# A fused recurrent and mixture-of-experts block: x loaded four chunks ahead, weights in four larger loads, and the normalisation on ScalarE

### What is the reference?

```python
def reference(x, W_hg, W_out, Wr, Wg, Wu, Wd, Sg, Su, Sd):
    xn = layernorm(x)                                   # (x - mean) / sqrt(var + 1e-5)
    # recurrent half: 256 channels, a scan along each sequence of 256 tokens
    hidden, gate = split(xn @ W_hg)
    z = sigmoid(gate)
    h[t] = (1 - z[t]) * h[t-1] + z[t] * (relu(hidden[t]) + 0.5)   # written in the reference in log space
    s = h @ W_out
    # mixture of experts: 16 experts of 64 columns, the two best of the softmax, and one shared of 128
    probs = softmax(xn @ Wr); cw = probs where among the top 2, else 0
    ffn = sum_e cw[:, e] * ((silu(xn @ Wg[e]) * (xn @ Wu[e])) @ Wd[e]) + (silu(xn @ Sg) * (xn @ Su)) @ Sd
    return x + s * silu(ffn)
```

### What does the change do?

The normalisation xn = (x - mean) * rstd is made by ScalarE as x * rstd + shift, and shift = -mean * rstd comes from two more small operations of GpSimd. x_in keeps its two buffers, but the load of a chunk is issued four chunks ahead, as soon as the normalisation of its buffer is done; those of the third and fourth chunk are issued ahead of the first spread of cw. The weights arrive in four arrays: W_front (router, W_hg, Sg, Su), W_gate and W_up in three loads on ScalarE's queue, and W_down on SyncE's; the second x waits for W_front, W_down for W_up. They are staged in the second buffer of cw instead of prod. The low part of the up weights is made by GpSimd in four pieces instead of by VectorE in one. In the first chunk the transpose and router of the second come three slots late (LATE) instead of one, VectorE's router steps too, and the first copy of cwT comes at slot 4 (CW0) instead of 3; TensorE's warm-up has 19 instead of 24 rounds.

```diff
...
 QLAG0 = 5
-WARM = 24
+WARM = 19
+LATE = 3
+CW0 = 4
 
...
...
         rstd = sb("rstd", [P, TT])
+        neg_mean = sb("neg_mean", [P, TT])
+        shift_n = sb("shift_n", [P, TT])
+        minus_one = sb("minus_one", [P, TT])
         xT_hi = sb("xT_hi", [P, 2, CT], F32R)
...
...
 
-        stage = prod[:, :, :].rearrange("p k n -> p (k n)")
-        assert at <= NF * CT
+        stage = cw[:, 1].rearrange("p b n -> p (b n)")
+        assert at <= NB * CT
 
...
...
                                               sem("rstd_ready"), sem("normalised"))
+        s_nm, s_root = sem("neg_mean_ready"), sem("root_ready")
         s_xT, s_xhi, s_xlo = sem("xT_in_psum"), sem("xT_hi_ready"), sem("xT_lo_ready")
...
...
             return stage[:, off[name]:off[name] + n]
-
-        def down_view(name, n):
-            return w_down[:, down_at[name]:down_at[name] + n]
 
...
             def load_x(ch):
-                if isinstance(ch.i, int) and ch.i == 0:
-                    pass
-                else:
+                if not isinstance(ch.i, int) or ch.i > 0:
                     sp.wait_ge(s_norm, ch.at(-2).n(1, 1))
-                c = ch.i * 2 + ch.par
-                sp.dma_start(x_in[:, ch.par], x_tiles[c]).then_inc(s_xin[ch.par], 16)
+                sp.dma_start(x_in[:, ch.par], x_tiles[ch.i * 2 + ch.par]).then_inc(s_xin[ch.par], 16)
 
             load_x(Chunk(0, 0))
-            sp.dma_start(view("g", NB * P), Wg).then_inc(s_w["g"], 16)
-            sp.dma_start(view("u", NB * P), Wu).then_inc(s_w["u"], 16)
+            sp.wait_ge(s_w["front"], 16)
             load_x(Chunk(0, 1))
-            sp.dma_start(down_view("o", NH * P), W_out).then_inc(s_w["o"], 16)
-            sp.dma_start(down_view("sd", P), Sd).then_inc(s_w["sd"], 16)
-            sp.dma_start(down_view("d", NB * P), Wd).then_inc(s_w["d"], 16)
+            sp.wait_ge(s_w["u"], 16)
+            sp.dma_start(w_down[:, :], W_down).then_inc(s_w["down"], 16)
+            load_x(Chunk(1, 0))
+            load_x(Chunk(1, 1))
 
             def chunk(ch, c):
-                if has(c, 2):
-                    load_x(ch.at(2))
                 if has(c, -2):
...
                     store(ch.at(-1))
+                if has(c, 4):
+                    load_x(ch.at(4))
                 if has(c, 1):
...
...
             spread(Chunk(0, 0), False)
-            chunks(sp, chunk)
+            chunks(sp, chunk, 2)
             last = Chunk(NCH // 2 - 1, 1)
...
...
                 nc.gpsimd.tensor_tensor(var_eps[:, :], meanvar[:, :, 1], eps[:, :], ALU.add).then_inc(s_ve, 1)
+                if not isinstance(ch.i, int) or ch.i > 0:
+                    pool.wait_ge(s_norm, ch.at(-1).n(1, 1))
+                nc.gpsimd.tensor_tensor(neg_mean[:, :], meanvar[:, :, 0], minus_one[:, :], ALU.mult).then_inc(s_nm, 1)
                 pool.wait_ge(s_ve, ch.n(1, 1))
-                nc.gpsimd.tensor_tensor(rstd[:, :], var_eps[:, :], minus_half[:, :], ALU.pow).then_inc(s_rstd, 1)
+                nc.gpsimd.tensor_tensor(rstd[:, :], var_eps[:, :], minus_half[:, :], ALU.pow).then_inc(s_root, 1)
+                pool.wait_ge(s_root, ch.n(1, 1))
+                pool.wait_ge(s_nm, ch.n(1, 1))
+                nc.gpsimd.tensor_tensor(shift_n[:, :], neg_mean[:, :], rstd[:, :], ALU.mult).then_inc(s_rstd, 1)
 
...
             rstd_of(Chunk(0, 1))
+            pool.wait_ge(s_hi_w, len(WCOLS))
+            for h in range(4):
+                w = slice(off["u"] + h * NB * P // 4, off["u"] + (h + 1) * NB * P // 4)
+                nc.gpsimd.tensor_tensor(w_lo[:, w], stage[:, w], w_hi[:, w].bitcast(F32), ALU.subtract)\
+                  .then_inc(s_lo_u, 1)
 
...
...
         def _(act):
-            act.dma_start(view("r", E), Wr).then_inc(s_w["r"], 16)
-            act.dma_start(view("hg", 4 * P), W_hg).then_inc(s_w["hg"], 16)
-            act.dma_start(view("s", P), Sg).then_inc(s_w["s"], 16)
-            act.dma_start(stage[:, off["s"] + P:off["s"] + 2 * P], Su).then_inc(s_w["s"], 16)
+            act.dma_start(stage[:, 0:off["g"]], W_front).then_inc(s_w["front"], 16)
+            act.dma_start(view("g", NB * P), W_gate).then_inc(s_w["g"], 16)
+            act.dma_start(view("u", NB * P), W_up).then_inc(s_w["u"], 16)
 
...
                     if name in names:
-                        act.wait_ge(s_w[name], 32 if name == "s" else 16)
+                        act.wait_ge(s_w[name if name in s_w else "front"], 16)
                         nc.scalar.activation(w_hi[:, off[name]:off[name] + cols], view(name, cols), ACT.Copy)\
                           .then_inc(s_hi_w, 1)
+
+            def normalise(ch, tiles, reused):
+                act.wait_ge(s_rstd, ch.n(1, 1))
+                if reused:
+                    act.wait_ge(s_xT, ch.at(-1).n(1, 1))
+                for t in tiles:
+                    last = nc.scalar.activation(xn[:, t], x_in[:, ch.par, t], ACT.Identity, bias=shift_n[:, t:t + 1],
+                                                scale=rstd[:, t:t + 1])
+                if TT - 1 in tiles:
+                    last.then_inc(s_norm, 1)
 
...
...
             nc.scalar.activation(silu_n[:, 0, 0:3], consts[:, :], ACT.Silu)
-            split_hi(("r", "hg", "s"))
+            split_hi(("r", "hg"))
             first = Chunk(0, 0)
+            normalise(first, range(TT), False)
+            split_hi(("s",))
             x_hi(first)
...
             copy_lgT(first)
+            normalise(Chunk(0, 1), range(TT), True)
+            split_hi(("u",))
 
             def chunk(ch, c):
-                late = 1 if c == 0 else 0
+                late = LATE if c == 0 else 0
                 for k in range(SLOTS):
...
                         router_silus(ch)
-                        split_hi(("u",))
-                    if c == 0 and k == 3:
+                    if c == 0 and k == CW0:
                         copy_cwT(ch, False)
...
...
                         ffn_silu(ch.at(-1))
-                    if k == 5 and has(c, 1):
+                    if k == 5 + late and has(c, 1):
                         router_silus(ch.at(1))
...
                         silu(ch, k, c)
+                    if k == 8 and has(c, 2):
+                        normalise(ch.at(2), range(TT // 2), True)
+                    if k == 9 and has(c, 2):
+                        normalise(ch.at(2), range(TT // 2, TT), True)
                     if k == 10 and has(c, 1):
...
...
                 last.then_inc(s_mv, 1)
-
-            def normalise(ch, tiles, reused):
-                dve.wait_ge(s_rstd, ch.n(1, 1))
-                if reused:
-                    dve.wait_ge(s_xT, ch.at(-1).n(1, 1))
-                for t in tiles:
-                    last = nc.vector.tensor_scalar(xn[:, t], x_in[:, ch.par, t], meanvar[:, t, 0:1], rstd[:, t:t + 1],
-                                                   ALU.subtract, ALU.mult)
-                if TT - 1 in tiles:
-                    last.then_inc(s_norm, 1)
 
...
...
             nc.vector.tensor_copy(wr_both[:, E:2 * E], w_lo[:, 0:E].bitcast(F32)).then_inc(s_lo_w, 1)
-            dve.wait_ge(s_const, CONSTS)
-            normalise(first, range(TT), False)
             split_lo(("hg", "s"))
...
             ln_mean_var(second)
-            split_lo(("g",))
             router_sum(first)
             router_sum_landed(first)
-            normalise(second, range(TT // 2), True)
+            split_lo(("g",))
             router_max(first)
             router_index(first)
-            normalise(second, range(TT // 2, TT), False)
             for link in (router_mask, router_masks_joined, router_inverse, router_exp, router_total, router_select,
...
                 ahead, ahead2, behind = has(c, 1), has(c, 2), has(c, -1)
-                late = 1 if c == 0 else 0
+                late = LATE if c == 0 else 0
                 for k in range(SLOTS):
...
                         rec_scan(ch, k - 1)
-                    if c == 0 and k == 1:
-                        split_lo(("u",))
                     if k == 3 and behind:
...
...
 
-                    if k == 3 and ahead:
+                    r = k - late
+                    if r == 3 and ahead:
                         router_sum(ch.at(1))
                         router_sum_landed(ch.at(1))
-                    if k == 5 and ahead:
+                    if r == 5 and ahead:
                         router_mask(ch.at(1))
-                    if k == 6 and ahead:
+                    if r == 6 and ahead:
                         router_inverse(ch.at(1))
-                    if k == 7 and ahead:
+                    if r == 7 and ahead:
                         router_total(ch.at(1))
-                    if k == 8 and ahead:
+                    if r == 8 and ahead:
                         router_weights(ch.at(1))
...
                         ln_mean_var(ch.at(2))
-                    if k == 8 and ahead2:
-                        normalise(ch.at(2), range(TT // 2), True)
-                    if k == 9 and ahead2:
```

(77 more changed lines are left out.)

### What did one profiled run look like?

One profiled execution on the slowest core, in us unless ns is written; L12 is line 12 of the kernel. 1 busy time (PEld: TensorE's weight loads), 2 busy tenths in 40 slices (PEclk: granted clock), 3 DMA queues, 4 the chain that ended last, 5 costly groups with the idle time before them and its releaser, 6 DMA issues.

```text
span 468.0 us, 6242 instructions
## 1 busy us (share of the span) xinstructions
PE 439.3 (94%) x1632; PEld 287.7 (61%) x1632; DVE 347.6 (74%) x985; ACT 201.5 (43%) x376; POOL 25.9 (6%) x45
## 2 busy tenths in 40 slices
PE   7764999999999999999999999999999899999996
PEld 6543656666566566656656666665666566666663
DVE  4834788787686977768697777869777686978664
ACT  3712533626344362634436263433626344362621
POOL 1101001010010101001010100001010010100000
PEclk9795999999999999999999999999999999999999
DMA  6073270733709073470907336190733609072550
GB/s 230 1 161 68 64 165 23 168 83 96 152 20 210 22 166 83 95 144 29 209 22 163 87 95 154 28 199 22 168 81 96 137 28 215 24 162 66 114 115 22
DMA packets 33196, 48.98 MB, mean 105 GB/s; under 512 B 2336, under 2 KB 12320, under 8 KB 33184
## 3 DMA queue, kind: packets, MB, share of 16 engines
q1 hardware_dynamic: 32464, 48.31, 45.3%
q10 hardware_dynamic: 720, 0.53, 0.4%
HBM read 44.11 MB, written 4.72 MB: 104 GB/s over the span
## 4 chain that ended last, share of the span: by engine, by line
PE 41%; DMA 32%; SPq 7%; DVE 4%; issue 3%; ACT 3%; ACTq 0%; DVEq 0%
DMA x_in<-in_x 27%; PE p_ffn L710 13%; SPq L241 6%; PE p_gate L627 5%; DMA cw_scratch<-cwT 5%; PE p_lin L627 5%; PE p_gate L629 4%; PE p_gate L628 4%; PE p_lin L629 4%; PE p_lin L628 4%; ACT silu_g L324 2%; DVE stats L391 1%; DVE prod L455 1%; PE p_rec L720 1%; ACT cwT L341 1%
## 5 line engine op out<-in xcount | busy, mean ns | idle before, releaser
L710 PE MATMUL p_ffn<-prod,w_down 128*128 128x512 f32 x288 | 148.0, 598 | 0.1
L627 PE MATMUL p_gate<-xT_hi,w_hi 128*128 128x512 f32 x176 | 124.2, 706 | 17.6 <-ACT silu_g L324 17.6
L324 ACT ACTIVATE silu_g<-p_gate 128x512 f32<-128x512 f32 x144 | 84.1, 593 | 118.7 <-PE p_gate L629 106.8
L445 DVE TENSOR_TENSOR prod<-p_lin,silu_g 128x512 f32<-128x512 f32 x144 | 97.9, 680 | 15.4 <-PE p_lin L629 12.3
L455 DVE TENSOR_TENSOR prod<-prod,cw 128x512 f32<-128x512 f32 x128 | 86.4, 677 | 2.4 <-DVE lg L460 1.2
L627 PE MATMUL p_lin<-xT_hi,w_hi 128*128 128x512 f32 x176 | 71.8, 408 | 0.0
L627 PEld LDWEIGHTS p_gate<-xT_hi,w_hi 128*128 128x128 f32 x176 | 33.7, 192 | 59.8 <-issue 32.5
L629 PE MATMUL p_gate<-xT_hi,w_lo 128*128 128x512 f32 x176 | 70.4, 400 | 0.0
L628 PE MATMUL p_gate<-xT_lo,w_hi 128*128 128x512 f32 x176 | 70.0, 398 | 0.0
L628 PE MATMUL p_lin<-xT_lo,w_hi 128*128 128x512 f32 x176 | 69.8, 396 | 0.0
L629 PE MATMUL p_lin<-xT_hi,w_lo 128*128 128x512 f32 x176 | 69.8, 396 | 0.0
(11 more groups left out here) (63 smaller groups left out, 359.5 us busy)
## 6 DMA issues: line engine op xcount, KB each, us to landing
cw<-cw_scratch SPq DMA_DIRECT2D x64, 512.0 KB, 8.3
x_in<-in_x SPq DMA_DIRECT2D x16, 256.0 KB, 10.6
x_out<-in_xT SPq DMA_DIRECT2D x16, 256.0 KB, 10.4
out_xT<-x_out SPq DMA_DIRECT2D x15, 256.0 KB, 2.0
prod<-in_Wg SPq DMA_DIRECT2D x1, 512.0 KB, 5.7
prod<-in_Wu SPq DMA_DIRECT2D x1, 512.0 KB, 6.8
w_down<-in_Wd SPq DMA_DIRECT2D x1, 512.0 KB, 7.3
cw_scratch<-cwT SPq DMA_DIRECT2D x16, 32.0 KB, 1.8
```

The costliest lines, as they stand in the source:

```text
L324: nc.scalar.activation(silu_g[:, par], p_gate[par][:, :], ACT.Silu).then_inc(s_silu, 1)
L445: nc.vector.tensor_tensor(prod[:, f], p_lin[par][:, :], silu_g[:, par], ALU.mult).then_inc(s_p, 1)
L627: nc.tensor.matmul(acc, w_hi[:, w], hi, start=start, stop=False)
L710: nc.tensor.matmul(p_ffn[:, :], w_down[:, at0:at0 + P], prod[:, f], start=f == 0, stop=f == NF - 1)\
```

### How fast was the old version?

| | before |
|---|---|
| time, median of 3 runs | 469.24 us (467.78 to 471.26) |
| the profiled execution: its time, its span | 469.81 us, 468.0 us |
| TensorE busy (PE) | 439.3 us (94%) |
| VectorE busy (DVE) | 347.6 us (74%) |
| ScalarE busy (ACT) | 201.5 us (43%) |
| GpSimd busy (POOL) | 25.9 us (6%) |
| DMA, mean over the span | 105 GB/s |

### Did it help?

The edit saved 3.5% of the run time.

| | before | after |
|---|---|---|
| time, median | 469.26 us (4 runs, 467.78 to 471.26) | 452.67 us (4 runs, 452.34 to 454.61) |
| ratio after to before, 95% interval | | 0.965 (0.961 to 0.970) |
| the profiled execution: its time, its span | 469.81 us, 468.0 us | 454.61 us, 452.6 us |
| TensorE, VectorE, ScalarE busy | 439.3, 347.6, 201.5 us | 436.5, 334.8, 226.5 us |

The change saves 16.6 us. The profiled execution after is the longest of its four, some 2 us above the median: its mean granted clock is 0.987 where the other three have 0.992. Its first 50 us are read with that in mind.

The account below looks back on a forecast made before the run. TensorE was taken to bound the kernel in the steady stretch, its work per chunk unchanged, so the saving comes from its gaps: 10.5 + 2 - 3 + 3 = 12.5 us, so 457 us, range 448 to 463.

Parts of the forecast that it names:

- The cause named: First chunk: VectorE, in order, waits for the third chunk's x_in, issued behind the cw loads; TensorE's longest wait is 10.5 us.
- the earlier x load: x issued ahead of any cw load: 10.5 us of wait, about 2 us of low clock, 3 us from 120 to 420 us.
- the rest of the change: First chunk's new waits lose 3 us; the start's moved transpose and ScalarE's normalisations are worth nothing.
- The gap of the first chunk: TensorE's wait for silu_g, about 10.5 us, goes; matmuls slowed by the low clock after it give about 2 us more.
- The later chunks: From 120 to 420 us, VectorE's earlier statistics may give back 3 us of some 7 us of TensorE idle.
- The new waits of the first chunk: cw copied a slot later, second chunk's combine weights only at slot 10 behind multiplies waiting for cw: 3 us lost.
- Trading the wait for xn against one for p_gate at the start: Transpose at slot 3 drops TensorE's 3.0 us wait for xn; 2 to 3 us for p_gate instead: nothing saved.
- The engine of the normalisation: ScalarE takes 64 normalisations, about 17 us; VectorE drops 64 of 340 ns; neither sets the pace, so worth nothing.
- The other side: Wait of about 10 us moves to first chunk's cw; ScalarE delays silu_g 0.3 us a chunk: 471 us; slower 0.04.

### Why was the prediction right in its total, and where two of its terms were wrong?

The forecast was 457 us, from a sum of 12.5 us saved; measured were 452.67 us, 16.6 us saved. The cause named was the right one. Of the terms, two were off: the earlier x load gave 23.6 us where the forecast had 15.5 (10.5 + 2 + 3), and the rest of the change cost 7.8 us where it had 3. That these two errors cancelled in part, so that the total came within 4 us, is luck.

**The main cause is the place of the x load.** In the kernel before, the load of x for the chunk after next was issued behind four broadcast loads of the router's weights on the same queue, and landed 10.6 us later (median); issued ahead of them it landed in 2.7 us. A load of the same size that stayed behind the broadcasts in the changed kernel still took 10.0 us. Issued four chunks ahead instead of two, the x load also went out sooner, and the runs don't tell the two effects apart; by an estimate from the issue times the order is enough in the later chunks, and not quite in the first. With only this load moved in the kernel before, the time fell from 468.4 us (13 runs of the kernel before, taken beside the experiments) to 444.9 us; with only this load put back in the changed kernel, it rose from 452.7 to 466.5 us, and the kernel was nearly as slow as before (ratio 0.997). The page "DMA: Bandwidth & Descriptors" of the Trainium skill says in its section "Queues, rings and completion order" that on each DMA engine descriptors are consumed in ring order; by that, a load issued behind others on its ring waits for them. The traces agree: 10.6 us behind the broadcasts, 2.7 us ahead of them.

**The gap of the first chunk: right.** The forecast took 10.5 us of TensorE's wait plus 2 us of matmuls at a low clock, 12.5 us, as the price of the late load there. With the load alone moved, the 4th chunk's transpose came at 69.00 us instead of 81.95: 12.95 us.

**The later chunks: right mechanism, size too small.** The forecast expected 3 us of 7 us of idle time to come back. The later chunks gave 11.0 us, because the late load made every chunk longer: VectorE stood 2.3 to 3.4 us at the statistics of x, ScalarE 5 to 6 us at the router's silu behind it, TensorE 0.2 to 1.3 us at p_gate. The period fell from 27.31 to 26.38 us, 0.93 us in each chunk, and TensorE's idle time from 120 to 420 us fell to nothing. That idle time was read as a ceiling, and it isn't one: 7 us in 300 us are 0.6 us a chunk, less than the 0.93 us that the period shows. The recorded matmuls run 0.39 us while they start 0.23 us apart, and such overlap hides part of each gap. Around p_gate, from the start of the last p_lin matmul to that of the second p_gate matmul, an undisturbed slot takes 1.32 us; in 12 chunks of the kernel before it took 1.74 to 2.84 us, 10.3 us more in all, where the records show 7.0 us of idle time. The page "Perfetto Trace Analysis" of the Trainium skill states in its section "Tensor Engine Instruction (MATMUL, LD_WEIGHTS)" that the end of such a record is estimated from the instruction's size; the overlap of the records here agrees with it. The step that failed is this term: the loss was read from recorded idle time, and then about halved, though nothing in the rows gave a reason why half should stay.

**The new waits of the first chunk: right kind, size too small.** The forecast took 3 us for the combine weights of the second chunk that now come at slot 10, and for cw copied a slot later. The wait for those combine weights is there, 2.2 us, in its place. But beside it stands one of 2.5 us for prod that the forecast had not seen, and around such waits the granted clock was low in one stretch of 10 us or another (0.83 at 40 to 50 us in this profile). With the second chunk's transpose and router and the first copy of cw put back to their old places the kernel took 447.99 us: 4.7 us is what the new places cost. The wait for prod fell to 1.2 us in that run, though ScalarE's first tanh still came at 17.8 us (12.5 us in the kernel before); with the normalisation back on VectorE the tanh came at 13.8 us and the wait was still 2.2 us. So the later tanh isn't the whole reason for it, and the rest stays open. All that the change does beside the x load costs 7.8 us (444.87 against 452.67 us). Of the 3.1 us between 444.87 and 447.99 us the period explains about 1 us (26.30 against 26.38 us over 12 chunks), and the 4th chunk's transpose, at 70.62 instead of 69.00 us, 1.6 us. The second chunk's transpose came no later (17.00 against 17.45 us), so these 1.6 us arise behind it. What makes the period 0.08 us longer in each kernel with the rest of the change was not found, and neither the four weight loads nor the shorter warm-up nor the low weights on GpSimd were tried alone.

**Trading the wait for xn against one for p_gate at the start: about right.** The forecast had 2 to 3 us of waiting for p_gate in place of 3.0 us for xn of the second chunk, so nothing saved. Measured were 1.6 us for p_gate and still 1.1 us for xn, the first chunk's. That wait was 1.2 us with the normalisation back on VectorE, so ScalarE isn't its cause.

**The engine of the normalisation: worth nothing, as forecast, shown only with the load early.** With it back on VectorE the changed kernel took 452.12 us, the same within its spread. One of its normalisations took 482 ns on ScalarE against 340 ns on VectorE, not the 271 ns that the estimate took from a copy of 64x128: 27.6 us of busy time for its line instead of 17. ScalarE, busy 50% of the span after, had room for it. With only the load put back in the changed kernel, however, the period was 26.65 us and not the 27.31 us of before. A VectorE with less to do may catch up sooner after it has stood at x; that is argued, as no run had the normalisation moved alone with the load late. The whole change gives no shorter period than the load alone (26.38 against 26.30 us).

**The other side did not come.** The forecast named a way to end at 471 us: the wait of about 10 us only moves to the first chunk's cw, and the normalisations on ScalarE hold up silu_g by 0.3 us a chunk. The longest wait of TensorE in the changed kernel behind 10 us is 2.5 us, and the period is 26.38 us on either engine.

### What carries over to other kernels?

Where one queue carries a large spread and a small load that an in-order engine stands at, issue the small one first and early; here that was worth 5%, and everything else in the change took a third of it back. Measure a loop by the distance of one instruction from chunk to chunk, not by the idle time of its busiest engine. When a change has several parts, try the one that the chain of waits names alone first: the other parts may bring nothing beside it and cost something of their own.

### What was not expected of the hardware?

An activation of 128x128 with a scale and a bias per partition took 482 ns (two in a row 0.87 us), where those of 128x512 took 593 ns (silu_g) to 714 ns (rec_a): a quarter of the elements, but two thirds of the time or more.

The clock of the first chunk doesn't follow the waits one to one. The changed kernel and the one with the normalisation back on VectorE had nearly the same waits of TensorE before 50 us (2.5 and 2.2 us for prod, 2.2 us for cw_tok in both), but the first was granted 0.91 at 20 to 30 us and 0.83 at 40 to 50 us, and the second 0.67 and 1.00. These are one profile each, the first of a run of 454.61 us with a mean granted clock of 0.987, the second of a run of 452.13 us with 0.992. Of the eight runs of the two kernels the two at 0.987 took 454.61 and 454.83 us, the six at 0.992 or more 451.63 to 452.98 us. So some 2 us of the spread go with the clock, and not with the kernel. At the lower of the two levels (1.2 GHz) the matmuls of a product start 0.43 us apart, at the upper (2.4 GHz) 0.23 us.
